# Modulation products moved to the first stage, and attention pairs consumed two behind instead of one

**Profile.** One profiled execution on the slowest core, in us unless ns is written; L12 is line 12 of the kernel. 1 busy time (PEld: TensorE's weight loads), 2 busy tenths in 40 slices (PEclk: granted clock), 3 DMA queues, 4 the chain that ended last, 5 costly groups with the idle time before them and its releaser, 6 DMA issues. The chain is left out here.

```text
span 4509.7 us, 48686 instructions; the slowest of 8 cores (4490.4 to 4509.7 us)
## 1 busy us (share of the span) xinstructions
PE 3509.1 (78%) x14970; PEld 1425.5 (32%) x14970; DVE 1183.4 (26%) x2423; ACT 678.2 (15%) x1156; POOL 494.6 (11%) x939
## 2 busy tenths in 40 slices
PE   3534777777777777777794338899999999999997
PEld 1222222222222222222243213444444444444443
DVE  0365222222222222222210440122222222222222
ACT  0242222222222222222200320000000000000000
POOL 1100000000000000000012001212212112112111
PEclk8556767777767777677795558899999999999999
DMA  9812000000000000000047204544444544545544
GB/s 206 141 66 61 15 10 15 15 15 15 15 10 15 15 15 15 14 15 15 15 70 109 41 14 78 92 74 75 74 76 72 77 73 75 78 73 75 78 73 113
DMA packets 135852, 246.67 MB, mean 55 GB/s; under 512 B 16449, under 2 KB 57538, under 8 KB 133314
## 3 DMA queue, kind: packets, MB, share of 16 engines
q0 software_dynamic: 132736, 209.93, 30.3%
q1 hardware_dynamic: 2882, 33.63, 2.1%
HBM read 444.94 MB, written 8.39 MB: 101 GB/s over the span
## 5 line engine op out<-in xcount | busy, mean ns | idle before, releaser
L542 PE MATMUL pacc<-h_full,rA 128*128 128x512 bf16 x2560 | 601.3, 396 | 31.9 <-DMA rA<-wk 19.6
L1102 PE MATMUL px<-h,rA 128*128 128x512 bf16 x2560 | 579.6, 386 | 1.7 <-issue 1.7
L1214 PE MATMUL pdn<-ysb,rD 128*128 128x512 bf16 x2560 | 567.6, 385 | 14.7 <-DVE ysb L1156 14.7
L1127 PE MATMUL px<-h,rA 128*128 128x512 bf16 x2560 | 565.6, 379 | 0.0
L542 PEld LDWEIGHTS pacc<-h_full,rA 128*128 128x128 bf16 x2560 | 256.5, 101 | 363.9 <-issue 91.6
L1144 DVE TENSOR_TENSOR ysb<-x1s,px 128x1024 bf16<-128x1024 bf16 x80 | 97.7, 1221 | 1038.4 <-PE px L1127 1038.4
L1214 PEld LDWEIGHTS pdn<-ysb,rD 128*128 128x128 bf16 x2560 | 253.0, 99 | 327.7 <-issue 35.9
L1102 PEld LDWEIGHTS px<-h,rA 128*128 128x128 bf16 x2560 | 253.5, 99 | 312.9 <-issue 20.9
L1127 PEld LDWEIGHTS px<-h,rA 128*128 128x128 bf16 x2560 | 250.5, 98 | 302.1
L1224 DVE SCALAR_TENSOR_TENSOR x_own<-pdn,gbcl,x_own 128x512 f32<-128x512 f32 x320 | 240.3, 751 | 338.8 <-PE pdn L1214 338.8
L1116 ACT ACTIVATE x1s<-px 128x1024 bf16<-128x1024 f32 x80 | 81.8, 1023 | 1454.2 <-PE px L1102 1454.2
(11 more groups left out here) (156 smaller groups left out, 2685.0 us busy)
## 6 DMA issues: line engine op xcount, KB each, us to landing
rA<-wg POOLq DMA_DIRECT2D x128, 256.0 KB, 5.0
rA<-wu POOLq DMA_DIRECT2D x128, 256.0 KB, 4.7
rD<-wd POOLq DMA_DIRECT2D x256, 128.0 KB, 5.4
rB<-wmodA POOLq DMA_DIRECT2D x48, 512.0 KB, 9.8
rB<-wmodB POOLq DMA_DIRECT2D x96, 256.0 KB, 6.2
xl<-ximg SPq DMA_DIRECT2D x16, 1024.0 KB, 5.8
rA<-wk POOLq DMA_DIRECT2D x32, 256.0 KB, 4.4
rA<-wq POOLq DMA_DIRECT2D x32, 256.0 KB, 4.4
```

The lines of the kernel that those rows point to most:

```text
L542: t.matmul(pacc[:, bank * 512:bank * 512 + 512], ub[:, (dc % 8) * 128:(dc % 8) * 128 + 128], moving_fn(dc, qtr), start=(dc == 0), stop=(dc ...
L1102: lambda t, ub=ub, dc=dc, half=half: t.matmul(px1[:, half * 512:half * 512 + 512], ub[:, (dc % 8) * 128:(dc % 8) * 128 + 128], h2[:, dc * ...
L1127: lambda t, ub=ub, dc=dc, half=half: t.matmul(px3[:, half * 512:half * 512 + 512], ub[:, (dc % 8) * 128:(dc % 8) * 128 + 128], h2[:, dc * ...
L1214: t.matmul(pdn[rot][:, :], ub[:, dloc * 128:dloc * 128 + 128], ysb[:, hc * 1024 + th * 512: hc * 1024 + th * 512 + 512], start=(hc == 0), ...
```

**Timings so far.**

- time, median of 3 runs (lowest to highest): 4509.64 us (4503.58 to 4560.37)
- profiled execution: its time, span of the slowest core: 4511.22 us, 4509.7 us
- TensorE busy: 3509.1 us, 78%
- VectorE, ScalarE busy: 1183.4 us, 678.2 us
- granted TensorE clock, mean, slowest core: 0.82
- 0 to 200 us: TensorE busy, clock, DMA share: 85.03 us, 0.73, 0.93
- 300 to 400 us: TensorE busy, matmuls, VectorE busy: 28.70 us, x231, 73.66 us
- 505 to 612 us (about one head): TensorE busy, clock: 82.68 us, 0.76
- 2300 to 2530 us: TensorE busy, clock, DMA share: 128.20 us, 0.64, 0.61

**Reference program.**

```python
mod = (_silu(L0_c) @ L0_wmod).reshape(L0_c.shape[0], 6, 1, -1)   # 2048 x 12288 weights
sa, ca, ga, sb, cb, gb = (mod[:, 0], mod[:, 1], mod[:, 2], mod[:, 3], mod[:, 4], mod[:, 5])
ga = (2 * (ga >= 0) - 1) * jnp.maximum(jnp.abs(ga), 0.25)
gb = (2 * (gb >= 0) - 1) * jnp.maximum(jnp.abs(gb), 0.25)
h = _layernorm(x, axis=-1) * (1 + ca) + sa
x = x + ga * _L0_attn_ref(h, ...)      # 16 heads of 128, causal softmax
h = _layernorm(x, axis=-1) * (1 + cb) + sb
x = x + gb * _L0_ffn_ref(h, ...)       # 8 experts of 1024, shared expert of 2048
```

**Patch.** All 96 blocks of 128 modulation columns are now made in stage 1, as 24 halves: 10 ahead of the layer norm, 14 behind its first 14 pieces. The units and their ring of buffers are gone from stage 3. In attention there are three buffers of exponentials instead of two, up to two pairs are held back instead of one, and held pairs of the first group may be consumed after fronts of the second.

```diff
-        for mbh in range(8):
+        for mbh in range(10):
             emit_mod_half(mbh // 2, mbh % 2, ringB, p_ma[0:1, 0:512], p_mt[:, :])
...
-        if s_idx < 4 and SUB1 >= 1:
-            emit_mod_half((8 + s_idx) // 2, (8 + s_idx) % 2, ringB,
+        if s_idx < 14 and SUB1 >= 1:
+            emit_mod_half((10 + s_idx) // 2, (10 + s_idx) % 2, ringB,
                           p_ma[0:1, 0:512], p_mt[:, :])
...
-    pt_sb = [es2.enter_context(nc.sbuf_tensor(f"pt{i}", [128, 1024], BF16)) for i in range(2)]
+    pt_sb = [es2.enter_context(nc.sbuf_tensor(f"pt{i}", [128, 1024], BF16)) for i in range(3)]
...
+        pend_q = []
+        def grp_tail(grp, t_av_last, nrow):
...
+            v_rec = em.op("vector", _recip, ...)
...
+            g_rl = emit_bcast(nrow[:, :], rl_b[:, :], pacc[:, 0:512], waits=w_rl, bf=True)
...
+            v_z = em.op("vector", ...)
...
+        def pop_back():
+            (grp0, R0, nrow0, ctx) = pend_q.pop(0)
+            t_av = emit_pair_back(ctx, R0, vt_last)
+            if not any(e[0] == grp0 for e in pend_q):
+                g["ngrow" + str(grp0)] = em.mark("tensor")
+                grp_tail(grp0, t_av, nrow0)
...
-            pend = None
-            t_av_last = None
             for p in range(R // 2):
                 ctx = emit_pair_front(h, grp, R, p, nrow[:, :], s_ng, vt_last)
-                if pend is not None:
-                    t_av_last = emit_pair_back(pend, R, vt_last)
-                pend = ctx
-            t_av_last = emit_pair_back(pend, R, vt_last)
...
+                pend_q.append((grp, R, nrow, ctx))
+                while len(pend_q) > 2:
+                    pop_back()
+        while pend_q:
+            pop_back()
...
-    for mc in range(48, 80):
-        emit_mod_unit(mc, ringB2, pm2[0:1, 0:128], pm2[:, 128:129])
     v_cb1 = em.op("vector", lambda v: v.tensor_scalar_add(cb1[:, :], mod_sb[:, 64:80], 1.0),
                   waits=[mod_evac[79]], inc=True)
     em.drain("vector")
+    emit_clamp(80, gbcl)
...
-            if e == 0:
-                for _ in range(2):
-                    mc = next(gb_iter, None)
-                    if mc is not None:
-                        emit_mod_unit(mc, ringB2, pm2[0:1, 0:128], pm2[:, 128:129])
```

More of the change, by code:

```diff
@@ L136, in pack_shared @@
     wm = _f(W["L0_wmod"])
-    wb = np.ascontiguousarray(
-        wm.reshape(DC, 128, MC, 128).transpose(2, 1, 0, 3)).reshape(MC, 128, DC * 128)
-    out["wmodB"] = np.ascontiguousarray(wb[48:])
     wa = wm.reshape(4, 4, 128, 12, 2, 512)
     wa = wa.transpose(3, 4, 0, 2, 1, 5)
-    out["wmodA"] = np.ascontiguousarray(wa[:6]).reshape(48, 128, 4 * 512)
+    out["wmodA"] = np.ascontiguousarray(wa).reshape(96, 128, 4 * 512)
     gw = _f(W["L0_ffn_gate_w"])
@@ L198, in build_nc @@
     d_shd = nc.dram_tensor("shd", [16, 128, DC * 128], F32, kind="ExternalInput")
-    d_wmodA = nc.dram_tensor("wmodA", [48, 128, 2048], F32, kind="ExternalInput")
-    d_wmodB = nc.dram_tensor("wmodB", [48, 128, DC * 128], F32, kind="ExternalInput")
+    d_wmodA = nc.dram_tensor("wmodA", [96, 128, 2048], F32, kind="ExternalInput")
     d_gatew = nc.dram_tensor("gatew", [128, DC * NE], F32, kind="ExternalInput")
@@ L527, in build_nc @@
          "k": None, "v": None, "vt": None, "q": None, "pp": [None, None],
-         "ptsb": [None, None], "zread": None}
+         "ptsb": [None, None, None], "zread": None}
     def proj_quarters(dst_sb, w_units, n_q, moving_fn, evac_scale, prev_use, qtr_base=0):
@@ L615, in build_nc @@
     pair_rot = [0]
+    pt_rot = [0]
     def emit_pair_front(h, grp, R, p, negm_row, negm_done, vtok_done):
@@ L619, in emit_pair_front @@
         pr = pair_rot[0] % 2
+        pti = pt_rot[0] % 3
         pair_rot[0] += 1
+        pt_rot[0] += 1
         ptens = pstp if pr == 0 else pacc
-        ptb = pt_sb[pr]
+        ptb = pt_sb[pti]
         w_st = [negm_done, misc["CG"]]
@@ L643, in emit_pair_front @@
         w_exp = [t_st]
-        if g["ptsb"][pr] is not None:
-            w_exp.append(g["ptsb"][pr])
+        if g["ptsb"][pti] is not None:
+            w_exp.append(g["ptsb"][pti])
         s_exp = em.op("scalar",
@@ L678, in emit_pair_front @@
                     em.drain("vector")
-        return (p, pr, ptb, last_dep, tca, tcb)
+        return (p, pti, ptb, last_dep, tca, tcb)
     def emit_pair_back(ctx, R, vtok_done):
-        (p, pr, ptb, last_dep, tca, tcb) = ctx
+        (p, pti, ptb, last_dep, tca, tcb) = ctx
         w_l = [last_dep]
@@ L705, in emit_pair_back @@
         t_av = em.mark("tensor")
-        g["ptsb"][pr] = t_av
+        g["ptsb"][pti] = t_av
         return t_av
@@ L773, in build_nc, with _recip @@
             stat_red[grp_] = emit_stats_job(job_, grp_, kq_done, q_done)
+        pend_q = []
+        def grp_tail(grp, t_av_last, nrow):
+            w_rc = [t_av_last]
+            if g["rowa2"] is not None:
+                w_rc.append(g["rowa2"])
+            def _recip(v, nrow=nrow):
+                with nc.allow_low_precision(reason="1/l multiplier applied to bf16 z"):
+                    return v.reciprocal(nrow[:, :], plr[0:1, 0:512])
+            v_rec = em.op("vector", _recip,
+                          waits=w_rc + [g["ngrow" + str(grp)]], inc=True)
+            em.drain("vector")
+            g["plr"] = v_rec
+            w_rl = [v_rec, g["pacc"][0]]
+            if g["rl"] is not None:
+                w_rl.append(g["rl"])
+            if g["pp"][1] is not None:
+                w_rl.append(g["pp"][1])
+            g_rl = emit_bcast(nrow[:, :], rl_b[:, :], pacc[:, 0:512], waits=w_rl,
+                              bf=True)
+            g["pp"][1] = g_rl
+            g["pacc"][0] = g_rl
+            g["rowa2"] = g_rl
+            g["ngrow" + str(grp)] = g_rl
+            v_z = em.op("vector",
+                        lambda v, h=h, grp=grp: v.tensor_mul(
+                            z_all[:, h * 1024 + grp * 512: h * 1024 + grp * 512 + 512],
+                            pz[:, :], rl_b[:, :]),
+                        waits=[t_av_last, g_rl], inc=True)
+            em.drain("vector")
+            g["pz"] = v_z
+            g["rl"] = v_z
+            g["zlast"] = v_z
+        def pop_back():
[4 more added lines that the diff above has]
+                grp_tail(grp0, t_av, nrow0)
         for grp in range(2):
@@ L915, in build_nc @@
     s_rd = es3.enter_context(nc.semaphore("s_rd"))
-    ringB2 = Ring(em, es3, "rB2", 4, 1024, BF16)
     ringD = Ring(em, es3, "rD", 18, 512, BF16)
@@ L927, in build_nc @@
     em.drain("vector")
+    emit_clamp(80, gbcl)
+    v_gbcl = [em.mark("vector")]
     ln2_state = {"mod_wait": v_cb1, "cast_extra": None}
@@ L1045, in build_nc @@
     ln2_rows_done = em.mark("scalar")
+    misc["pm2_free"] = em.mark("scalar")
     gx = {"px1": s_sg, "px3": comb_rows_done, "comb_ready": {},
@@ L1050, in build_nc @@
     pdn_rot = [0]
-    gb_iter = iter(range(80, 96))
-    v_gbcl = [None]
     for e in range(NEU):
@@ L1083, in build_nc @@
         for hc in range(HC):
-            if e == 0:
-                for _ in range(2):
-                    mc = next(gb_iter, None)
-                    if mc is not None:
-                        emit_mod_unit(mc, ringB2, pm2[0:1, 0:128], pm2[:, 128:129])
-                if hc == HC - 1:
-                    emit_clamp(80, gbcl)
-                    v_gbcl[0] = em.mark("vector")
             gu = gu_pend[0]
@@ L1171, in build_nc @@
                 w_cb.append(misc["g_cb_prev"])
-            if misc.get("pm2_free") is None:
-                misc["pm2_free"] = mod_evac[95]
             w_cb.append(misc["pm2_free"])
```

**After the run.** Faster: a run takes 4.7% less time than it did.

The changed kernel takes 0.9527 of the time of before, with a 95% interval of 0.9514 to 0.9541: 4.7% faster.

The account below looks back on a forecast made before the run. TensorE's in-order queue, mostly waiting, was taken to set the time in all three places. Sum: 4510 - 158 (units) - 85 (expert 0) + 103 (halves) - 85 (attention) = 4285 us; predicted 4280, range 4210 to 4345.

Parts of the forecast that it names:

- The units ahead of the second layer norm: Before the second layer norm: 32 modulation units run alone, cb's addition waits 156.9 us for them; removing them saves about 158.
- Expert 0 was forecast to give 85 us: Expert 0's gate and up products: without 16 units waiting for weights, their 189 us span nears 111; saves 85 us.
- The halves in stage 1: First stage: the work returns as 12 half blocks, two ahead of the layer norm (+25 us), ten behind pieces (+78).
- 12.5 us ahead of the layer norm, 7.8 behind a piece: First stage, cost per half: 12.5 us from two halves' starts; behind a piece 22.1 us against 14.3 without, so 7.8.
- Loads do not limit them: First stage, halves behind layer norm pieces: twelve microseconds of transfer fit into a piece's 22.
- Attention was forecast to give 85 us: Attention: mask waits ahead of the row sums, 7.0 us a head, 113 in all; two pairs held back save 85.
- some 1.5 us: Attention: the part of the last pair's mask wait that stays in each head with two pairs held back.
- the wait for the reciprocal would stay: Attention: this wait stays, since the reciprocal's broadcast still stands directly behind a group's last product; no gain counted.
- Fewer idle stretches might also keep the clock up; I count nothing for that: TensorE's clock: less idling might keep it higher; 0 us counted in the sum.
- The way to the other side: Halves load-bound against x tiles, 25 us each (+200), attention gaining nothing: 4567 us; slower by over 2% had chance 0.01.

**Why the prediction was right.**

The main cause: the kernel is 4.7% faster because TensorE's queue waits less, at two separate places. Moving the modulation products to the first stage, alone, gave a ratio of 0.9697 (137 us). Holding back two attention pairs instead of one, also across the groups, alone gave 0.980 (90 us). Both together gave 0.9527, 0.2 points off the product of the two. Of the 222.7 us that core 5 lost, 184 are idle time of TensorE.

**The units ahead of the second layer norm were forecast to give 158 us, from one wait of 156.9 us.** Right: the stretch with them shrank by 165.3 us, from 461.6 to 296.3. It also holds the two units that stood ahead of expert 0's first product. The gain was whole because nothing overlapped them: the second layer norm begins with a value that the last of them makes. Buffers for four units' loads instead of two, in the kernel before, took the wait only to 114.8 us, so the work had to leave the place, not merely be fed better. The Trainium skill, in DMA: Bandwidth & Descriptors, section "Anatomy of one DMA — SWDGE (gpsimd) path", gives a load a fixed part of about 2 us besides its bytes, mostly the wait for completion; by its formula 256 KB would take an estimated 2.6 us. The unit loads took 5.9 us in the median before, and 8.9 with twice the buffers. One load's price does not fit here, and the 3 us that came with the deeper ring point to loads waiting for each other; what each part of the 5.9 us is, no run shows.

**Expert 0 was forecast to give 85 us, from 189 us for 16 products that need 111; its gate and up products gave 75.4.** This was right in size, since the other two units of the 16 are counted in the stretch before: 165.3 + 75.4 = 240.7 against a forecast of 243.

**The halves in stage 1 were forecast at 103 us and cost 94.7.** The step "12.5 us ahead of the layer norm, 7.8 behind a piece" measured 12.2, and 7.3 for each of the ten added behind pieces. What makes them cheap behind a piece is the overlap. TensorE and ScalarE work on the half while VectorE finishes the piece, and the loads have 21.7 us to land in. With all 24 halves ahead of the layer norm, the fourteen moved ones cost 12.8 us each and the kernel took 61 us more than the changed one. "Loads do not limit them" was said of the halves behind pieces and was right: from the first piece on TensorE has no wait for a load in the changed kernel's stage 1. Ahead of the pieces it waits for most halves' loads, up to 2.7 us at a time after the first.

**What the forecast did not say is that the work also changed its form.** In the old place a unit cost 156.9 / 32 = 4.9 us for 128 columns; a half ahead of the layer norm, where nothing overlaps it either, costs 12.5 us for 512, or 3.1 for 128. With the attention change alone the ratio was 0.980, and with all halves ahead of the layer norm besides it was 0.9662: the move without any overlap is worth some 62 us, and the overlap behind the pieces the other 61 (four of the halves that lost it had it before the change too, so the 62 is rather low). Form and place weren't taken apart further: no run put halves where the units stood. From 12.5 us a half, eight of them there would take 100 us instead of 157, an estimate.

**Attention was forecast to give 85 us, by masks no longer waited for.** Right in size: 82.4 us in the whole change, 90 with the attention change alone. The mask waits fell from 114.3 to 39.0 us. The step that left "some 1.5 us" a head was low: 2.4 stay, mostly as 0.38 and 1.94 at the end of group 1. The forecast's own terms, 113 us of waits less 16 x 1.5, make 89 and not 85, so the 85 lay nearer to the 75 us of waits that went than its working did. The busy time of the same matmuls fell by 6.5 us besides, which the prediction had left out. That the wait for the reciprocal would stay was right: 133.0 and 133.3 us.

**"Fewer idle stretches might also keep the clock up; I count nothing for that"** was right for this change, 0.76 before and after, but lucky. With one pair held across the groups the matmuls of attention took 26 us less than with two, and with two pairs but none held across they took 19 us more; the table further down has the rows.

**The way to the other side,** halves that become bound by loads at 25 us each and an attention that gains nothing, happened in neither part.

Not explained: the experts' passes after the first down products took 5.7 us more on core 5 and as much on core 7, but on the other six cores they changed by less than 2 us. With the modulation alone moved it was cores 0 and 3 that took 1617.6 and 1619.1 us, and core 5 took 1610.7. Why single cores are longer stays open.

**What to carry to other kernels.**

Work that a later stage needs only as an input, and that nothing there can overlap, belongs into the gaps of an earlier stage; its price is read from a place where the kernel already does the same thing (here 21.7 less 14.1 us), not from its duration alone. Ahead of that stage the same work cost 12.8 us instead of 7.6. Price each wait of an in-order queue by its own row and add them up: here the waits were independent, and core 5 lost 222.7 us where the sum said 225 (the slowest core, which sets the time, some 213). When work moves, ask also whether its form changes: here about half of the move's gain needed no overlap at all. And in attention, either step alone took most of its gain: against the kernel with only the modulation moved (0.9697), holding two pairs within the groups gave 0.9584, holding one across them 0.9568, and both 0.9527.

**What the runs showed of the hardware.**

How TensorE's time splits between waits and clock was not foreseen. Core 0, attention alone, the same 4832 matmuls each time (modulation in stage 1 except in the first row):

| attention | length | TensorE busy | idle | mask waits |
|---|---|---|---|---|
| one pair held back, not across groups | 1821.5 | 1396.2 | 425.3 | 114.7 |
| two, not across groups | 1765.3 | 1406.2 | 359.1 | 47.2 |
| one, across groups | 1755.5 | 1360.8 | 394.7 | 68.6 |
| two, across groups (the change) | 1736.9 | 1386.9 | 350.0 | 39.1 |

From the first row to the second, 66 us of idle time went and 10 us of busy time came; the third had 36 us more idle time than the second and 45 us less busy time. The first row with the modulation moved as well is 1818.5, 1393.5, 425.0, 113.7. The other undisturbed cores agree: busy time 1403 to 1415 us in the second row, 1352 in the third, 1385 to 1391 in the fourth (two cores, for which records of about a hundred matmuls are missing, left out). Less waiting does not mean a higher clock. The last head shows where the busy time comes from. Before, the row sums of group 0 go over from 1.01 us for a pair of matmuls to 0.59 us within the group (TensorE's timeline, core 5):

```profile
2194.81 1.01 PE L689 MATMUL plr<-pt,ones_bf 128*1 128x512 bf16 x2
2198.45 0.59 PE L689 MATMUL plr<-pt,ones_bf 128*1 128x512 bf16 x2 [0.38 <-DVE pt L668]
2202.41 0.59 PE L689 MATMUL plr<-pt,ones_bf 128*1 128x512 bf16 x2 [2.83 <-DVE pt L668]
2207.70 0.58 PE L328 MATMUL pacc<-rowbf,ones_row_bf 1*128 1x512 bf16 x1 [4.16 <-DVE rowbf L812]
```

After, they stay at 1.01 us through the whole of group 0 and on beyond the reciprocal's wait:

```profile
2218.81 1.01 PE L688 MATMUL plr<-pt,ones_bf 128*1 128x512 bf16 x2
2222.64 1.01 PE L688 MATMUL plr<-pt,ones_bf 128*1 128x512 bf16 x2
2228.78 0.58 PE L324 MATMUL pacc<-rowbf,ones_row_bf 1*128 1x512 bf16 x1 [4.16 <-DVE rowbf L783]
...
2234.94 1.01 PE L688 MATMUL plr<-pt,ones_bf 128*1 128x512 bf16 x2
2238.18 0.59 PE L688 MATMUL plr<-pt,ones_bf 128*1 128x512 bf16 x2
```

The two durations belong to the two levels, 1.2 and 2.4 GHz: the granted clock is 0.50 from 2204 to 2224 us and 1.00 from 2238 to 2249. The Trainium skill, in TensorE: Matmul & The Clock Gate, section "What's actually happening", says that the gate has two states and that activity lifts it to the upper one; both levels are in these rows, but the activity did not lift it soon. Here steady work from 2203 us on, with one gap of 1.3 us, did not before the wait of 4.16 us came. With pairs consumed at each group's end, TensorE was busy without a gap for 26.8 us of the last head at 0.50 (core 0; stretch, then columns as above), before the row sums went over to 0.59 us:

```profile
2251.22:2278.05 26.83, 26.83 (x57) 3.29 (x57) 2.63 (x14) 8.19 (x8) 0.00 (x0) 0.50 0.00 1
```

So the same matmuls get the lower level for different lengths of time in the variants. What decides when the level changes, and so why one variant's matmuls take 26 us less than another's, stays open.
